# The order in which VectorE weighs gathered samples and finishes rows, in a deformable convolution with a spectral mixer

## The diff under test

In the loop over q from 1, VectorE weighs image 1 of a row right behind image 0 and then finishes the other row. Before, it finished the other row between the two images. The same instructions run, in another order; for the last q the weighing of the next block falls away in both.

```diff
@@ -512,13 +512,12 @@
                 if q + 1 < NQ:
                     positions(q + 1)
                 weigh(q, 1, 0)
+                weigh(q, 1, 1)
                 finish(q, 0)
-                weigh(q, 1, 1)
                 if q + 1 < NQ:
                     weigh(q + 1, 0, 0)
+                    weigh(q + 1, 0, 1)
                 finish(q, 1)
-                if q + 1 < NQ:
-                    weigh(q + 1, 0, 1)
```

## The computation

```python
def reference(x, ...):                        # x: (4, 64, 32, 32) float32
    x = x + conv(_ln_c(x), ...)               # _ln_c: over the 64 channels of a pixel
    t = tokens(x)                             # (4, 1024, 64)
    t = t + ffn(_ln_t(t), ...)
    return from_tokens(t)

def conv(x, ...):                             # deformable 3x3 convolution
    offset = conv2d(x, offset_w, offset_b, 1, 1)
    mask = sigmoid(conv2d(x, mask_w, mask_b, 1, 1))
    # each of 9 taps reads 4 corners at a position that depends on the data
    val = ((1 - ly) * (1 - lx)) * gather(y0, x0) + ((1 - ly) * lx) * gather(y0, x0 + 1) \
        + (ly * (1 - lx)) * gather(y0 + 1, x0) + (ly * lx) * gather(y0 + 1, x0 + 1)
    out = einsum('bcthw,oct->bohw', val * mask, w)
    out = (out - bn_mean) * scale + bn_beta
    return out * sigmoid(out)

def ffn(x, sigma, phi, M_u, M_plus, M_minus, log_weights, gumbel):
    # 4 branches over the first 1024, 512, 256 and 128 tokens, mixed with weights
    # U_plus, U_minus: causal convolutions along the tokens with 16 filters phi
    # branch = U_plus . sigma^0.25 . M_plus + U_minus . sigma^0.25 . M_minus + 3 lags . M_u
    return sum(branch[i] * weight[i] for i in range(4))
```

## The kernel as it stood

| | before |
|---|---|
| median of 3 runs, us | 533.58 |
| profiled execution, us | 531.93 |
| span of the profile, us | 529.9 |
| PE (TensorE) busy, us | 434.0 (82%) |
| DVE (VectorE) busy, us | 310.9 (59%) |
| ACT (ScalarE) busy, us | 263.8 (50%) |
| POOL (GpSimd) busy, us | 292.1 (55%) |
| mean granted TensorE clock | 0.91 |
| chain that ended last, by engine | PE 55%, POOL 15%, DVE 12%, issue 8%, ACT 4%, DMA 4% |

### Profiler output for the unedited kernel

The page is one execution under the profiler, slowest core; times in us unless marked ns, Lnnn a source line. Parts: engine busy times, 40 slices in busy tenths (PEclk is TensorE's granted clock), DMA queues, the critical chain, the costliest instruction groups (busy, mean ns, idle before and its releaser), DMA issues.

```text
span 529.9 us, 10982 instructions
## 1 busy us (share of the span) xinstructions
PE 434.0 (82%) x4444; PEld 328.9 (62%) x4444; DVE 310.9 (59%) x755; ACT 263.8 (50%) x597; POOL 292.1 (55%) x295
## 2 busy tenths in 40 slices
PE   4938833439637997999899999966998899989997
PEld 3514523328535774777678787954766587867775
DVE  5979757796767579647661917889476707120000
ACT  3113411105433885677545565641898377735554
POOL 2006777777777777777777773677777720000000
PEclk9977975559987999999989999997999799989999
DMA  5969899533333333333333332233333310000000
GB/s 146 189 179 281 264 268 351 159 104 101 106 100 112 105 104 108 102 103 92 106 111 108 103 96 75 72 100 110 110 102 97 114 41 2 1 11 1 1 1 10
DMA packets 46542, 57.61 MB, mean 109 GB/s; under 512 B 16554, under 2 KB 36914, under 8 KB 46493
## 3 DMA queue, kind: packets, MB, share of 16 engines
q0 software_dynamic: 13824, 37.77, 24.0%
q1 hardware_dynamic: 25781, 16.70, 11.2%
q10 hardware_dynamic: 6888, 2.46, 2.4%
HBM read 54.59 MB, written 6.78 MB: 116 GB/s over the span
## 4 chain that ended last, share of the span: by engine, by line
PE 55%; POOL 15%; DVE 12%; issue 8%; ACT 4%; DMA 4%; SPq 2%; POOLq 0%
PE bank L853 33%; POOL G L264 15%; PE bank L866 10%; PE bank L886 3%; ACT u_conv L642 3%; PE bank L803 3%; PE bank L793 2%; DVE sil L452 1%; DMA corner_table<-padded 1%; PE bank L814 1%; PE bank L876 1%; DMA off_bias<-in_L_conv_mask_b_dram 1%; PE bank L845 1%; DMA padded<-n_uT 1%; SPq L224 1%
## 5 line engine op out<-in xcount | busy, mean ns | idle before, releaser
L264 POOL DMA_INDIRECT G<-corner_table,idx x288 | 289.5, 1005 | 134.9 <-issue 86.9
L642 ACT ACTIVATE u_conv<-bank,f_scale 64x256 f32<-64x256 f32 x384 | 180.3, 469 | 94.5 <-PE bank L853 88.4
L853 PE MATMUL bank<-filt,u_hi 128*128 128x258 f16 x1152 | 199.6, 274 | 1.3 <-ACT u_conv L642 0.7
L853 PE MATMUL bank<-filt,u_lo 128*128 128x258 f16 x576 | 157.0, 273 | 0.0
L853 PEld LDWEIGHTS bank<-filt,u_hi 128*128 128x128 f16 x1152 | 104.0, 96 | 35.8 <-issue 12.9
L439 DVE TENSOR_TENSOR G<-G,bank 128x2304 f32<-128x2304 f32 x32 | 81.6, 2550 | 27.5 <-DMA G<-corner_table,idx 27.2
L866 PE MATMUL bank<-u_conv,mixw 128*64 128x128 f32 (+1 forms) x1280 | 85.0, 263 | 0.5 <-issue 0.5
L866 PEld LDWEIGHTS bank<-u_conv,mixw 128*64 128x64 f32 x1280 | 60.4, 139 | 21.2 <-issue 20.7
L853 PEld LDWEIGHTS bank<-filt,u_lo 128*128 128x128 f16 x576 | 55.2, 96 | 9.5
L814 PE MATMUL bank<-ident_swap,u_tok 128*128 128x128 f32 x32 | 9.3, 381 | 45.5 <-DVE u_lo L474 45.5
L440 DVE TENSOR_TENSOR G<-G 128x1152 f32<-128x1152 f32 x32 | 43.5, 1358 | 1.1
(11 more groups left out here) (157 smaller groups left out, 397.7 us busy)
## 6 DMA issues: line engine op xcount, KB each, us to landing
filt<-filter_rows SPq DMA_DIRECT2D x16, 514.0 KB, 10.0
G<-corner_table,idx POOLq DMA_INDIRECT x288
corner_table<-padded SPq DMA_DIRECT2D x8, 544.5 KB
mixw<-in_x_dram SPq DMA_DIRECT2D x2, 512.0 KB, 5.8
filt<-in_L_ffn_M_phi_plus_dram SPq DMA_DIRECT2D x8, 128.0 KB, 5.0
filt<-n_L_ffn_M_phi_minus_dram ACTq DMA_DIRECT2D x8, 128.0 KB, 6.3
padded<-n_uT SPq DMA_DIRECT2D x16, 64.0 KB
out_dram<-o_sb ACTq DMA_DIRECT2D x8, 128.0 KB, 2.2
```

What stands on the lines that cost most here:

```text
L264: pool.indirect_dma_start(G[:, k, tap, :], None, table[bp], bass.IndirectOffsetOnAxis(ap=idx[:, q % 2, k, tap:tap + 1], axis=0)).then_inc( ...
L642: last = act.activation(u_conv[half, k % 2, b2], c, ACT.Copy, scale=f_scale[half, k:k + 1])
L853: last = pe.matmul(conv_ps[b2][:, 0:2 * NCOL].rearrange("c (t a) -> c t a", t=2), u[:, NJ * bp + j2, b2].rearrange("s p c -> s (p c)"), h, ...
```

## Expected

Gathers were taken to bound passes 0 and 1, TensorE from pass 1's hosted rows through pass 3, gathers again in pass 4. Terms 11.7 + 0.3 + 1.9 + 0.6 = 14.5 us, plus perhaps 0.5 clock, gave 548.5 us, range 544.5 to 551.5.

## Measured

Run time went up by 2.4%.

The changed kernel takes 545.27 us (median of 10 runs, 542.62 to 548.55) against 533.05 us of the kernel before in the same comparison (10 runs, 530.47 to 534.65): ratio 1.0242, 95% interval 1.021 to 1.0273, so 12.2 us slower by the medians. The engines run as many instructions as before. TensorE is busy for 2.0 us more; the rest of the 11.0 us of span are waits.

The account below looks back on a forecast made before the run.

Parts of the forecast that it names:

- gathers lead in passes 0 and 1: Passes 0 and 1: gathers landing every 11.6 us set the pace; TensorE idles 10.39 us for block 1's second-row finish.
- pass 0 costs 11.7 us: End of pass 0: image 1 lands at 161.67, the finish ends at 173.1, not 161.5, so pass 1 starts 11.7 us later.
- the cost is paid once: After pass 0: the 11.7 us are paid once, since TensorE leads from pass 1's hosted rows through pass 3.
- pass 1 adds 0.3 us by a tight wait: Pass 1: the extra weighing overruns a shorter VectorE wait by about 0.3 us.
- the extra weighing fits into VectorE's wait for the exponential: Passes 2 and 3: the extra weighing of 4.7 us fits into VectorE's 7.6 us wait, adding nothing.
- pass 4 adds 1.9 us: Pass 4: row 1's finish waits for the next block's image 1, 378.3 against 364.4, 13.9 us later; adds 1.9 us.
- pass 5 adds 0.6 us by a tight wait: Pass 5: a tight wait as in pass 1 adds about 0.6 us.
- more idle time costs 0.5 us of clock: Whole kernel: more TensorE idling may cost some clock, perhaps 0.5 us.

## Afterwards

### Why the time rose, and where the prediction was right

The main cause: at the end of pass 0 TensorE waits for VectorE to finish block 1's second row, and the new order makes VectorE first wait for one more gather and weigh it. In the changed kernel that gather lands at 160.50 us, and the finish ends at 172.0 us instead of 161.5.

The half of the change that puts the next block's image 1 ahead of the finish of row 1 is enough for this. At block q = 1 alone it took the kernel from 533.29 to 543.09 us (ratio 1.0208, 1.0134 to 1.0282), 9.8 us, against 12.2 us for the whole change (533.05 to 545.27, ratio 1.0242). In the kernel with that one swap the gathers of two images land 11.6 us apart (148.87 and 160.43 us). The exponential that the finish needs was there at 150.31, and the finish began only at 165.08: work whose input was ready stood behind work whose data was not.

The other half, image 1 of row 1 ahead of the finish of row 0, took the kernel to 540.37 us alone (ratio 1.0131, 1.0066 to 1.0196), and the two don't add up. In the changed kernel this half makes row 0 late by 12.2 us, so the exponential for row 1 comes at 160.34 instead of 149.10, as late as the gather; the weighing in front then costs the finish another 4.7 us. With the one swap as with the whole change, the finish ends 11.5 us behind the landing of that gather (160.43 to 171.88 and 160.50 to 171.96 us).

In the kernel with the one swap VectorE idles for 6.82 us ahead of that weighing and doesn't take the finish meanwhile. The Trainium skill states in "TensorE: Matmul & The Clock Gate", in the table at its top, that the queues of ScalarE, VectorE and GpSimd are "strict FIFO"; the trace agrees.

Point by point:

- That gathers lead in passes 0 and 1 and TensorE stands idle for the finish (10.39 us before the turn of the tokens): right. In the changed kernel it idles 14.09 us for row 0 and 9.57 us for row 1 in pass 0.
- That pass 0 costs 11.7 us: right in kind, 1.3 us too high. Row 1's `u_lo` starts 10.42 us later. The sum took 161.67 us as the landing, and the changed kernel shows it at 160.50. Half of that is the whole gather stream, 0.65 us earlier in this execution (126.09 against 126.74 us for the same weighing of block 1). The row at 161.67 had no wait for a gather in front of it, since VectorE was busy until then, so it gave only an upper bound; but the bound was close. With the one swap the same gather, with a wait in front, came 34.89 us behind that weighing (125.54 to 160.43), and 161.67 is 34.93 us behind it. The other half microsecond of the changed kernel (34.41 us) stays open.
- That the cost is paid once, as TensorE leads afterwards: right for the changed kernel (10.42, 10.53, 10.57 and 10.58 us later at blocks 1 to 4). But of pass 1 the prediction says two things, that the gathers set the pace and that TensorE leads, and TensorE leads there only because of the delay. With the old order kept at q = 1 alone the kernel took 546.00 us, none the better: block 1 was on time and block 2 was 10.2 us late. With the old order kept for q = 1 to 3 the kernel took 533.92 us against 534.43 (ratio 1.0015, 0.9975 to 1.0054). So the cost belongs to the stretch in which the gathers lead, not to one block; from q = 4 the changed order as a whole is free within that interval. With the old order for q = 1 and 2 only, where TensorE has fallen behind in part, it took 537.57 us (ratio 1.0066, 1.0031 to 1.0101).
- That pass 1 adds 0.3 us by a tight wait: it added 0.1 (10.42 to 10.53 us).
- That in passes 2 and 3 the extra weighing fits into VectorE's wait for the exponential: right. In pass 3 that wait went from 7.61 to 2.96 us, 4.65 us less, and the block's finish moved by nothing more.
- That pass 4 adds 1.9 us, as 13.9 us of delay take the place of 12.0: it added 1.4 (10.58 to 12.00 us). The two parts of this term show apart: with the next block's image 1 put ahead of the finish of row 1 at q = 5 alone, that finish came 6.8 us later and the kernel took 538.70 us (ratio 1.0113, 1.0046 to 1.0179), and in the whole change the indices of block 6, 4.7 us sooner behind the finish of block 4, pay most of it back. GpSimd's gathers for block 6 started at 339.72 us, forecast as 341.1, because the delay was 10.6 us by then and not 12.0. The 1.4 us that pass 4 added are not shown to be the order's, though: the kernel with the one swap at q = 1, which has the old order in pass 4, lost 1.1 us there too (10.52 to 11.59 us).
- That pass 5 adds 0.6 us by a tight wait: this step failed, it gave back 0.9 us (12.00 to 11.09). VectorE was free of the weighing at about 416.65 us (4.66 us from its start, as elsewhere) and used the exponential at 416.79, so the wait was hit almost exactly and cost nothing. Nor is the gain shown to be the order's: from the finish of block 5 to that of block 6 it took 48.09 us before, 47.18 us in the changed kernel and 47.38 us in the kernel with the one swap at q = 1, which runs this pass in the old order. What was gained stands at the two ends of the pass: from the turn of the tokens to the first filter matmul 5.13 us against 5.69, with the matmul group over `mu` between them at 2.27 us against 2.83, and the finish itself 0.24 us shorter.
- That more idle time costs 0.5 us of clock: not seen in the profile. In pass 0 the granted clock fell, see below, but TensorE was waiting there anyhow, and PE's busy time rose by 2.0 us in the whole, which is what pass 0 alone added (25.67 to 27.75 us), ahead of waits. The term isn't empty elsewhere: with the old order for q = 1 and 2 only, TensorE waited 3.23 us at the end of pass 2 and not 1.98 as with the old order up to q = 3, and 1.5 us more were lost behind that wait, at a mean granted clock of 0.90 against 0.95.
- The sum of the steps was 14.5 us, with the clock and rounding 14.9; the spans differ by 11.0 us and the medians by 12.2. The misses in passes 0, 4 and 5 (1.3, 0.5 and 1.5 us) and the clock's 0.5 make up nearly all of the 3.9 us between the sum and the spans. The forecast of 548.5 us was 3.2 us too high, and its rise of 14.9 us 2.7 us too large by the medians. Part of that closeness is luck: the medians differ by 1.3 us more than the two profiled spans, which are those of faster executions (531.93 and 542.86 us against medians of 533.05 and 545.27). The slowest execution of the changed kernel, 548.55 us, has a mean granted clock of 0.884 and the fastest, 542.62 us, 0.899. So the clock may have its part in that scatter; it isn't shown to be its cause.

The windows below are pass 0 up to the turn of the tokens, of the kernel before and then of the changed one; the columns are the stretch, its length, the busy time (and instructions) of PE, PEld, DVE, ACT and POOL, the granted clock, the share of the DMA engines and GB/s.

```profile
120.00:161.60 41.60, 25.67 (x498) 23.37 (x496) 28.41 (x72) 17.29 (x43) 31.61 (x33) 0.91 0.35 102
```

```profile
120.00:171.90 51.90, 27.75 (x494) 24.95 (x490) 32.37 (x73) 17.42 (x43) 39.41 (x42) 0.76 0.35 105
```

10.3 us are added with the same TensorE work, the granted clock falls from 0.91 to 0.76, and GpSimd goes on gathering: 42 gathers instead of 33, which is one image's 9 more. The pass now lasts until one gather later.

Some smaller readings carry the point on pass 5. These are VectorE's rows at the end of pass 5, of the kernel before:

```profile
405.46 0.45 DVE L451 TENSOR_SCALAR expo<-expo 128x128 f32<-128x128 f32 x1 [3.39 <-ACT expo L608]
...
412.20 0.29 DVE L474 SCALAR_TENSOR_TENSOR u_lo<-u_tok,u_hi 128x128 f16<-128x128 f32 x1
```

and of the changed one:

```profile
411.99 2.56 DVE L439 TENSOR_TENSOR G<-G,bank 128x2304 f32<-128x2304 f32 x1 [0.44 <-DMA G<-corner_table,idx]
...
416.79 0.23 DVE L451 TENSOR_SCALAR expo<-expo 128x128 f32<-128x128 f32 x1
...
423.29 0.35 DVE L474 SCALAR_TENSOR_TENSOR u_lo<-u_tok,u_hi 128x128 f16<-128x128 f32 x1
```

TensorE at the start of pass 5, first of the kernel before and then of the kernel with the one swap at q = 1, which has the same order there:

```profile
364.51 0.80 PE L814 MATMUL bank<-ident_swap,u_tok 128*128 128x128 f32 x2 [4.90 <-DVE u_lo L474]
...
367.44 2.83 PE L886 MATMUL bank<-n_uT,mu 64*64 64x256 f32 x12
```

```profile
376.05 0.80 PE L816 MATMUL bank<-ident_swap,u_tok 128*128 128x128 f32 x2 [4.84 <-DVE u_lo L474]
...
378.98 2.16 PE L888 MATMUL bank<-n_uT,mu 64*64 64x256 f32 x12
```

### What to carry to other kernels

In an engine's list, work whose input is ready and for which another engine waits should stand ahead of work that waits for a transfer; here one such inversion, in the stretch in which the gathers set the pace, cost 9.8 us. In pass 3, where TensorE was behind, the same inversion only filled a wait (7.61 us before, 2.96 after). Undoing an inversion at the block where its delay shows may save nothing, as the delay reappears at the next block with the same limit: it has to be undone in the whole stretch (q = 1 alone 546.00 us, q = 1 to 3 533.92 us). A row with no wait before it gives only the latest moment at which its data may have landed. And a step of about 1 us between two single profiles is not yet an effect of the change: compare it with a third kernel that has the old order in that place.

### What the runs showed of the hardware

The granted clock after one and the same wait isn't the same in each execution. At the end of pass 1 TensorE waited 3.33 us in the kernel before and 3.36 us in the kernel with the changed order from q = 4, whose order is the old one up to there. TensorE of the kernel before, and its windows behind the wait (columns as above):

```profile
208.41 0.49 PE L814 MATMUL bank<-ident_swap,u_tok 128*128 128x128 f32 x2 [3.33 <-DVE u_lo L474]
...
209.41 0.81 PE L876 MATMUL bank<-ident_swap,x_tok 128*128 128x128 f32 x4
```

```profile
208.80:212.80 4.00, 4.00 (x25) 2.16 (x24) 3.93 (x3) 0.67 (x2) 3.08 (x4) 0.64 0.52 134
```

The same of the other kernel:

```profile
210.69 0.80 PE L819 MATMUL bank<-ident_swap,u_tok 128*128 128x128 f32 x2 [3.36 <-DVE u_lo L474]
...
212.47 1.23 PE L881 MATMUL bank<-ident_swap,x_tok 128*128 128x128 f32 x4
```

```profile
211.20:215.20 4.00, 4.00 (x22) 2.65 (x22) 3.93 (x3) 0.66 (x2) 3.09 (x4) 0.50 0.48 134
```

In one the turn of the tokens and the four matmuls behind it took 0.49 and 0.81 us and the clock fell only somewhat later (0.64 over the 4 us); in the other they took 0.80 and 1.23 us, at 0.50 of full speed throughout, which is 1.2 GHz. Block 3 was finished 54.66 us behind block 2 in the first and 55.90 us in the second, so such a wait can be worth about 1 us of a profile's span either way. The same is seen in pass 4, where the kernel with the one swap at q = 1 has the order of the kernel before. Its waits there are alike (1.31 and 2.96 us against 1.34 and 2.96), and still its granted clock from the finish of block 5's first row to that of the second was 0.85 against 0.98. The 20 matmuls of its convolution took 1.73 us against 1.31, and that stretch took 18.53 us against 17.47. The Trainium skill's "TensorE: Matmul & The Clock Gate", section "What's actually happening", has the two levels, 1.2 GHz for an idle array and 2.4 GHz for a busy one; these rows agree, with 0.50 of full speed behind the wait and 0.97 over pass 2.
